# Attention with GpSimd's masks, a table of value sums, packed reciprocals, a third odd buffer, and the value sums between a pair's fourth and fifth score

## The edit

- The mask on the diagonal is no longer a product of TensorE into the scores; GpSimd sets the masked entries of `probs` to 0 after the exponential (`select`), one instruction for four heads, 256 in all, and the value products of that half wait for it.
- The sums of the values behind a block come out of a table `v_after`. It is made in the projection stage: VectorE sums each block's normalised rows, GpSimd adds the sums up from the end, TensorE projects them. GpSimd's `sum_later` and half of the products in `behind` go; VectorE adds the table's column in four instructions of 128 columns.
- The sums of weights have 32 equal rows for each head. One row of each head is spread over 32 partitions by DMA (128x16), VectorE inverts that, and two further DMA stages through a scratch in DRAM bring the reciprocals back to 128x512. The division and the store come later.
- `probs` has three buffers for the odd blocks in place of two.
- The value products of the pair before (`tops`) stand between the fourth and the fifth score of a pair, not at its end; the transposed maxima move from the third to the fifth spot.

```diff
+            pool.wait_ge(x_sums_ready, KC * CHUNKS)
+            pool.memset(of_batch(x_after, SB - 1), 0.0).then_inc(x_after_ready, 1)
+            for k in range(SB - 2, -1, -1):
+                pool.wait_ge(x_after_ready, SB - 1 - k)
+                pool.tensor_tensor(of_batch(x_after, k), of_batch(x_after, k + 1), of_batch(x_sums, k + 1), ALU.add)\
+                    .then_inc(x_after_ready, 1)
...
+                nc.vector.tensor_reduce(x_sums[:, c, bass.ds(n * RT, RT)], ps_t[:, c % 2].rearrange("p (r t) -> p r t", t=P),
+                                        AX.X, ALU.add).then_inc(x_sums_ready, 1)
...
+            dve.wait_ge(sums_projected, 1)
+            nc.vector.tensor_copy(v_after[:, :, :], ps_t[:, 0, 0:GROUPS * B * SB].rearrange("p (g k) -> p g k", g=GROUPS))\
+                .then_inc(v_after_ready, 1)
+            dve.wait_ge(v_after_ready, 1)
...
+            pe.wait_ge(x_after_ready, SB)
+            for g in range(GROUPS):
+                for c in range(KC):
+                    last = nc.tensor.matmul(ps_t[:, 0, g * B * SB:(g + 1) * B * SB], w_raw[:, 2, c, g * P:(g + 1) * P],
+                                            x_after[:, c], start=(c == 0), stop=(c == KC - 1))
+            last.then_inc(sums_projected, 1)
...
-EVENS, ODDS = 3, 2
+EVENS, ODDS = 3, 3
...
-            if q == 2:
+            if q == HG:
...
+    def selected(p, half):
+
+        s = step_at[p]
+        j = 2 * (p - starts[s]) + half - RT * (s % TC)
+        return RT * s + j + 1 if j >= 0 else 0
...
+            def pack(s):
+
+                sp.wait_ge(bottom_read, s + 1)
+                for h in range(HG):
+                    sp.dma_start(packed[h * DH:(h + 1) * DH, :], bottom[h * DH:h * DH + 1, :]).then_inc(packed_loaded, 16)
+
+            def store_inverse(s):
+                sp.wait_ge(packed_inv_ready, s + 1)
+                if s >= 2:
+                    sp.wait_ge(inverse_loaded, 16 * HG * (s - 1))
+                sp.dma_start(inv_scr[s % 2].rearrange("h (p e) -> (h p) e", e=CH // DH), packed_inv[:, :]).then_inc(inv_stored, 16)
+
+            def spread_inverse(s):
+                sp.wait_ge(inv_stored, 16 * (s + 1))
+                if s:
+                    sp.wait_ge(att_lo_ready, s)
+                for h in range(HG):
+                    sp.dma_start(quotient[h * DH:(h + 1) * DH, :], inv_scr[s % 2, h].partition_broadcast(DH))\
+                        .then_inc(inverse_loaded, 16)
...
-                for s in ended(p, 6):
+                for s in ended(p, 8):
                     store(s)
+                for s in ended(p, 5):
+                    spread_inverse(s)
+                for s in ended(p, 4):
+                    store_inverse(s)
+                for s in ended(p, 3):
+                    pack(s)
...
-            def sum_later(g, ks):
-                n = SB - 2
-                for k in ks:
-                    if k == n - 1:
-                        pool.wait_ge(v_loaded[g % 2], 16 * (g // 2 + 1))
-                        if g > 0:
-                            pool.wait_ge(side_ready, BEHINDS[TC * g - 1].number + 1)
-                    else:
-                        pool.wait_ge(v_later_ready, n * g + n - 1 - k)
-                    rest = v_in[:, g % 2, SB - 1] if k == n - 1 else v_later[:, k + 1]
-                    pool.tensor_tensor(v_later[:, k], v_in[:, g % 2, k + 1], rest, ALU.add).then_inc(v_later_ready, 1)
+            def select(p, half):
+
+                w0 = slot(p, half)[4]
+                pool.wait_ge(probs_ready, 2 * HG * p + HG * half + HG)
+                block = probs[:, probs_buffer(p, half), :, w0:w0 + P]
+                pool.affine_select(out=block, in_=block, compare_op=ALU.is_ge, fill=0.0,
+                                   base=0, pattern=[[0, HG], [1, P]], channel_multiplier=-1).then_inc(probs_selected, 1)
...
             def divide(s):
-                pool.wait_ge(inverse_ready, RT * (s + 1))
-                if s:
-                    pool.wait_ge(att_lo_ready, s)
-                pool.tensor_tensor(att[:, :], top[:, s % 2], inverse[:, :], ALU.mult).then_inc(att_ready, 1)
+                pool.wait_ge(inverse_loaded, 16 * HG * (s + 1))
+                pool.wait_ge(top_read, s + 1)
+                pool.tensor_tensor(quotient[:, :], top[:, s % 2], quotient[:, :], ALU.mult).then_inc(att_ready, 1)
...
-            sum_later(0, range(SB - 3, -1, -1))
             for p in range(PAIRS + 1):
-                for s in ended(p, 4):
+                for s in ended(p, 7):
+                    att_low(s)
+                for s in ended(p, 6):
                     divide(s)
-                for s in ended(p, 5):
-                    att_low(s)
+                if p < PAIRS:
+                    for half in range(2):
+                        if selected(p, half):
+                            select(p, half)
                 if p:
                     add_pair(p - 1)
                 for s in begun(p, 1):
                     count_later(s)
-                for lag in range(2, 7):
-                    for s in begun(p, lag):
-                        if s % TC == TC - 1 and s + 1 < STEPS_:
-                            sum_later(s // TC + 1, range(SB - 3 - 3 * (lag - 2), max(-1, SB - 6 - 3 * (lag - 2)), -1))
...
-                nc.vector.tensor_tensor(later_v[:, :], ps_side[:, u.bank], weight0[:, s % 2], ALU.mult)\
-                    .then_inc(side_read, 1)
+                g, c = divmod(s, TC)
+                b, gg = divmod(g, GROUPS)
+                for tb in range(RT):
+                    cols, k = slice(tb * P, (tb + 1) * P), b * SB + RT * c + tb
+                    last = nc.vector.scalar_tensor_tensor(later_v[:, cols], ps_side[:, u.bank, cols], v_after[:, gg, k:k + 1],
+                                                          weight0[:, s % 2, cols], ALU.add, ALU.mult)
+                last.then_inc(side_read, 1)
...
-            def invert(s, piece):
-                cols = slice(P * piece, P * (piece + 1))
-                if piece == 0:
-                    dve.wait_ge(bottom_read, s + 1)
-                    if s:
-                        dve.wait_ge(att_ready, s)
-                nc.vector.reciprocal(inverse[:, cols], bottom[:, cols]).then_inc(inverse_ready, 1)
+            def invert(s):
+                dve.wait_ge(packed_loaded, 16 * HG * (s + 1))
+                if s:
+                    dve.wait_ge(inv_stored, 16 * s)
+                nc.vector.reciprocal(packed_inv[:, :], packed[:, :]).then_inc(packed_inv_ready, 1)
...
-                    for lag, piece in ((3, 0), (4, 2)):
-                        for s in ended(p, lag):
-                            if q in (3, 7):
-                                invert(s, piece + q // 4)
+                    if q == HG:
+                        for s in ended(p, 4):
+                            invert(s)
...
-                masked = j >= RT * c
                 if p == starts[s] and half == 0 and h == 0:
                     pe.wait_ge(nm_stored, 64 * (s + 1))
                 if n >= BANKS:
                     pe.wait_ge(probs_ready, n - BANKS + 1)
-                last = nc.tensor.matmul(ps_scores[:, n % BANKS, w0:CH], k_stack[0:STACK, par, h, j * P:(j + 1) * P],
-                                        q_stack[0:STACK, c, h, w0:CH], start=True, stop=not masked)
-                if masked:
-                    last = nc.tensor.matmul(ps_scores[:, n % BANKS, w0:w0 + P], ident_b[:, :], mask_kq[:, :],
-                                            start=False, stop=True)
-                last.then_inc(scores_ready, 1)
+                nc.tensor.matmul(ps_scores[:, n % BANKS, w0:CH], k_stack[0:STACK, par, h, j * P:(j + 1) * P],
+                                 q_stack[0:STACK, c, h, w0:CH], start=True, stop=True).then_inc(scores_ready, 1)
...
-                pe.wait_ge(v_later_ready, (SB - 2) * (g + 1))
                 for tb in range(RT):
-                    k = RT * c + tb
-                    out = ps_side[:, u.bank, tb * P:(tb + 1) * P]
-                    last = nc.tensor.matmul(out, v_in[:, g % 2, k], later[:, :], start=True, stop=(k == SB - 1))
-                    if k < SB - 1:
-                        rest = v_in[:, g % 2, SB - 1] if k == SB - 2 else v_later[:, k]
-                        last = nc.tensor.matmul(out, rest, ones[:, :], start=False, stop=True)
+                    last = nc.tensor.matmul(ps_side[:, u.bank, tb * P:(tb + 1) * P], v_in[:, g % 2, RT * c + tb], later[:, :],
+                                            start=True, stop=True)
...
+                if selected(p, half):
+                    pe.wait_ge(probs_selected, selected(p, half))
...
-                if p >= 1:
-                    tops(p - 1, 0)
-                    tops(p - 1, 1)
+                    if q == HG - 1 and p >= 1:
+                        tops(p - 1, 0)
+                        tops(p - 1, 1)
```

(89 more changed lines are left out.)

3 lines of the change are left out of this document (removed).

## What the kernel has to compute

```python
def _layernorm(x, axis=-1, eps=1e-05):
    m = jnp.mean(x, axis=axis, keepdims=True)
    v = jnp.var(x, axis=axis, keepdims=True)
    return (x - m) / jnp.sqrt(v + eps)
...
    def _L0_attn_ref(x, Wq, Wk, Wv, Wo):
        HEADS = 16
        B, T, _ = x.shape
        H = HEADS
        Dh = Wq.shape[1] // H
        q = (x @ Wq).reshape(B, T, H, Dh)
        k = (x @ Wk).reshape(B, T, H, Dh)
        v = (x @ Wv).reshape(B, T, H, Dh)
        scores = jnp.einsum('bthd,bshd->bhts', q, k)
        mask = jnp.tril(jnp.ones((T, T), dtype=scores.dtype))
        scores = scores * mask
        attn = jax.nn.softmax(scores / T ** 0.5, axis=-1)
        out = jnp.einsum('bhts,bshd->bthd', attn, v).reshape(B, T, H * Dh)
        return out @ Wo
...
    x = L0_attn_x
    x = x + _L0_attn_ref(_layernorm(x, axis=-1), L0_attn_Wq, L0_attn_Wk, L0_attn_Wv, L0_attn_Wo)
    x = x + _L0_ffn_ref(_layernorm(x, axis=-1), ...)
```

## Baseline

| what | before |
|---|---|
| median of 3 runs (lowest to highest) | 3582.18 us (3576.63 to 3584.45) |
| profiled execution, its time / its span | 3577.98 us / 3576.3 us |
| TensorE matmul busy, share of the span | 3336.5 us, 93% |
| VectorE busy | 2358.2 us, 66% |
| GpSimd busy | 1981.0 us, 55% |
| ScalarE busy | 1545.9 us, 43% |
| L828 PE, product with the mask, x1024 | 237.9 us busy, 232 ns each |
| L735 VectorE, reciprocal of 128x128, x256 | 241.3 us busy, 945 ns each |
| L628 GpSimd, sum of a pair's blocks, x640 | 1227.4 us busy, 1938 ns each |

### Profiler output for the unedited kernel

How to read it: one execution, slowest core, us unless ns; L and a number is a source line. 1 busy time by engine, 2 the same in 40 slices (tenths; PEclk the granted TensorE clock), 3 DMA queues, 4 the chain that set the end, 5 groups by cost and what they waited for, 6 DMA issues and landing times. The chain is left out here.

```text
span 3576.3 us, 54629 instructions
## 1 busy us (share of the span) xinstructions
PE 3336.5 (93%) x19692; PEld 2034.9 (57%) x19692; DVE 2358.2 (66%) x5244; ACT 1545.9 (43%) x3153; POOL 1981.0 (55%) x1480
## 2 busy tenths in 40 slices
PE   7999998999999999999999999999999998589997
PEld 6888885455455555555555555555555553158886
DVE  4333244767777677776777767777677772248888
ACT  2222221455555555555555555555555554011111
POOL 0000003375675666666666666666666666049999
PEclk9999997999999999999999999999999999799999
DMA  4445456223213232132322323223222200535452
GB/s 179 178 180 190 176 189 168 48 58 76 72 43 78 58 76 66 50 78 58 75 64 52 78 58 75 61 55 78 58 72 59 55 28 16 180 136 177 156 183 89
DMA packets 211293, 341.80 MB, mean 96 GB/s; under 512 B 19636, under 2 KB 56500, under 8 KB 210536
## 3 DMA queue, kind: packets, MB, share of 16 engines
q1 hardware_dynamic: 211048, 338.61, 31.9%
HBM read 202.23 MB, written 134.23 MB: 94 GB/s over the span
## 5 line engine op out<-in xcount | busy, mean ns | idle before, releaser
L773 ACT ACTIVATE probs<-ps_scores 128x512 f32<-128x512 f32 (+3 forms) x2560 | 1241.1, 535 | 1106.5 <-PE ps_scores L825 505.5
L628 POOL TENSOR_TENSOR probs<-probs 128x1024 f32<-128x1024 f32 (+2 forms) x640 | 1227.4, 1938 | 608.1 <-PE ps_top L883 608.1
L681 DVE TENSOR_REDUCE maxima<-ps_side 128x1 f32<-128x512 f32 x1536 | 988.5, 678 | 296.0 <-PE ps_side L846 294.4
L846 PE MATMUL ps_side<-k_stack,q_stack 96*128 96x512 f32 (+3 forms) x2560 | 1074.4, 425 | 94.2 <-DVE maxima L681 53.2
L825 PE MATMUL ps_scores<-q_stack,k_stack 98*128 98x512 f32 (+3 forms) x2560 | 979.5, 389 | 14.8 <-ACT probs L773 13.5
L825 PEld LDWEIGHTS ps_scores<-q_stack,k_stack 98*128 98x128 f32 x2560 | 486.3, 190 | 340.2 <-issue 176.7
L846 PEld LDWEIGHTS ps_side<-k_stack,q_stack 96*128 96x128 f32 x2560 | 498.9, 195 | 311.9 <-DVE maxima L681 171.4
L678 DVE CUSTOM_DVE_ANT_0 ps_side<-ps_side,mask_qk 128x128 f32<-128x128 f32 (+3 forms) x1024 | 494.7, 494 | 155.8 <-PE ps_side L846 154.7
L883 PE MATMUL ps_top<-probs,v_in 128*32 128x512 f32 (+3 forms) x5120 | 541.9, 541 | 0.0
L894 PE MATMUL ps_bottom<-probs,ones 128*32 128x512 f32 (+1 forms) x2560 | 308.0, 553 | 2.4 <-POOL probs L628 2.4
L147 POOL TENSOR_TENSOR var_eps<-moments,eps 128x4 f32<-128x4 f32 x16 | 3.2, 200 | 497.7 <-DVE moments L166 497.7
(11 more groups left out here) (163 smaller groups left out, 4046.9 us busy)
## 6 DMA issues: line engine op xcount, KB each, us to landing
qk_scr<-qk_out SPq DMA_DIRECT2D x128, 512.0 KB, 2.8
q_stack<-qk_scr SPq DMA_DIRECT2D x192, 256.0 KB, 5.0
k_stack<-qk_scr SPq DMA_DIRECT2D x192, 256.0 KB, 4.9
x_in<-in_L_attn_x SPq DMA_DIRECT2D x32, 1024.0 KB, 9.7
att_scr<-att_out SPq DMA_DIRECT2D x64, 512.0 KB, 3.1
attT<-att_scr SPq DMA_DIRECT2D x32, 1024.0 KB, 8.0
v_scr<-v_out SPq DMA_DIRECT2D x64, 256.0 KB, 2.0
v_in<-v_scr SPq DMA_DIRECT2D x16, 1024.0 KB, 8.0
```

What stands on the lines that cost most here:

```text
L628: pool.tensor_tensor(probs[:, one, hs, w0:CH], probs[:, one, hs, w0:CH], probs[:, other, hs, w0:CH], ALU.add).then_inc(pair_summed, 1)
L681: nc.vector.tensor_reduce(to, scores, AX.X, ALU.max).then_inc(side_read, 1)
L773: nc.scalar.activation(probs[:, probs_buffer(p, half), h, w0:CH], ps_scores[:, n % BANKS, w0:CH], ACT.Exp, scale=SCALE).then_inc(probs_rea ...
L846: nc.tensor.matmul(ps_side[:, u.bank, 0:width], q_stack[0:QK_ROWS, c, h, tb * P:(tb + 1) * P], k_stack[0:QK_ROWS, par, h, sc * CH:sc * CH ...
```

## Expected

The prediction took TensorE to bound the attention and summed 3582 - 51 - 55 - 70 + 25 + 3 = 3434 us. It predicted 3430 us, with a range of 3355 to 3510 us.

## Timing with the edit

Faster: a run takes 3.6% less time than it did.

The changed kernel takes 3448.89 us (median of 4, 3446.72 to 3451.63), the kernel before 3579.4 us beside it: a ratio of 0.9635, with a 95% interval of 0.9618 to 0.9652, or 131 us less. The profiled execution took 3449.57 us, with a span of 3447.8 us.

What follows compares the result with a forecast made beforehand.

Steps and rivals of the forecast that it cites:

- TensorE's own work and its idle time count: Attention: TensorE bounds it, busy 476.28 us in 500, so its own work and 114 us of idle time over the stage count.
- Reciprocals and the middle of a pair, 70 us: Attention: VectorE loses 241 us of reciprocals and catches up during mid-pair value products; 70 us off TensorE's 114 us idle time.
- Masks 51 us: Scores on the diagonal: 1024 mask products removed from TensorE, each holding up the next by about 0.05 us; 51 us saved.
- products with ones 55 us: Value sums: products with ones removed from TensorE, 60 steps with about four, each holding up the next 0.23 us; 55 us saved.
- GpSimd late on the diagonal, 25 us lost: Diagonal: GpSimd's select stands ahead of the previous pair's sum, delaying sums of weights 0.2 us in 128 pairs; 25 us lost.
- The tail of the projection, 3 us: Projection stage: it gets a short tail, adding some 3 us.

## Review

### Why the prediction was right

**The direction and the range were right; that the sum came so near was luck, for its errors cancelled.** The prediction was 3430 us in a range of 3355 to 3510, the time 3448.89 us. The main cause of the gain is the reciprocals: put into the kernel before alone, the packed reciprocals with their later division took it from 3579.52 to 3488.08 us, 91 of the 131 us. Most of that is VectorE's queue: in the pairs of blocks in which a step's reciprocals stood, 68 us went ahead of side products, which wait for a bank that VectorE frees. The rest can be laid out as a chain of kernels, each with its ratio to the kernel before and the difference in us of 3579:

| kernel | ratio | difference |
|---|---|---|
| before | 1 | |
| with packed reciprocals alone | 0.9744 | -92 us |
| also masks on GpSimd, table of value sums, third buffer | 0.9594 | -54 us |
| also value products in the middle of a pair | 0.9536 | -21 us |
| also transposed maxima at the fifth spot: the whole change | 0.9635 | +35 us |

The sizes hold for this order of steps; a part is worth something else beside other parts: the value products in the middle bring 21 us here and 8 us with the transposed maxima at the fifth spot.

**"TensorE's own work and its idle time count": right as a frame.** But TensorE was busy for 476.28 us in a stretch of 500 before and for 476.81 us after, so the 24 us of idle time in 500 that the prediction meant to shrink were as many after. The packed reciprocals alone raised the busy time to 489.55 us; the other moves brought new waits.

**Reciprocals and the middle of a pair, 70 us: mis-sized, 113 us measured** (92 and 21). The prediction took 70 us off TensorE's 114 us of idle time for the reciprocals that leave VectorE and for the value products in the middle of a pair. It was right that VectorE's reciprocals stand ahead of maxima which TensorE needs. It was too low to size the gain by idle time: with the packed reciprocals alone TensorE's idle time fell from 23.72 to 10.45 us in 500, some 66 us over the attention, and the gain was 91 us. Products overlap, so that part of a wait is hidden in the durations of busy products: at one such wait the next product started 0.80 us after the one before it where 0.24 us is usual, and 0.40 us of that counted as idle. Counted from one first score to the next, the pairs with two reciprocals shrank by 0.3 to 1.06 us and of the twelve others of a group one by 0.53 us while the rest changed by at most 0.19 us, which makes about 0.33 us of TensorE for each reciprocal of 0.945 us (5.31 us over 16), the later division included, or 0.27 us by the 68 us ahead of side products alone.

**Masks 51 us and products with ones 55 us: too high, 54 us measured for both** when they were left out together beside the packed reciprocals, the third buffer with them, which made no difference when it was taken out (3448.5 against 3448.89 us). With the masks alone put back into the changed kernel it took 55 us more, as the estimate of 0.05 us each says. With the value sums alone put back (two odd buffers on both sides) it took 21 us more and not 55. That step failed: it took the 0.23 us between two starts for what would be saved. The products with ones did take 50 us by their starts, but without them TensorE got to the next bank sooner and waited there for VectorE, which now reads the value sums in four instructions of 344 ns in place of one of 692 ns; that wait was 22.6 us where it is 2.5 us with the sums put back.

**GpSimd late on the diagonal, 25 us lost: hardly so.** The prediction feared that the selects hold up GpSimd's sums of a pair, and with them TensorE's sums of weights. TensorE's sums of weights waited 9.8 us for GpSimd in the whole kernel. A select took 634 ns, where the prediction had 0.6 us. The danger was real, for another reason than the selects' own time: with the reciprocals and the division put back at their old place in the changed kernel, it took 3586.87 us, and with the division one pair later 3464.42 us. A division that waits at the head of GpSimd's queue holds up the selects and sums behind it. This is also why the later division belongs to the change as much as the packing: with it, 241 us of reciprocals cost 16 us, because they then fall to spots right around the value products and the sums of weights, in which VectorE's maxima have a pause. That last reason was argued from their places, not isolated. In the order of the kernel before, packing and later division were not parted by a run. But there TensorE's sums of weights waited only 2.4 us for GpSimd, and of the 96 us by which the packing and the later division shortened the attention, 68 us went ahead of side products, which wait for VectorE. So at most some 28 us are left for GpSimd's queue in that order, by this estimate.

**The transposed maxima: not in the sum at all, 35 to 40 us lost.** The prediction passed over this move of one line. With it undone, the kernel took 3408.88 us, the fastest of all that ran. VectorE waits 101.6 us in 56 steps for ScalarE's copy at the fifth spot and 33.9 us at the third. That is one cause and not the whole: with the value products at the end of a pair this wait is 31.6 us at the fifth spot and 41.0 us at the third, and the fifth spot still costs 26 us (3456.4 against 3430.41 us), of which the cause stays open. Against the forecast the terms thus came to 43 us more gain, 52 us less gain, 25 us of loss that did not come and 35 us of loss that was left out: 19 us slower in all. From the sum of 3434 us, with a kernel before of 3579 us in place of 3582, that makes 3450 us.

**The tail of the projection, 3 us: small as foreseen.** The first score starts at 616.5 us where it was 615.1. At the other end, the way from the last sum of weights to the end grew from 545.6 to 551.4 us, which fits the three DMA stages behind the last step: with the packed reciprocals alone it was 551.2 us, and with the reciprocals put back into the changed kernel 546.8 us.

### What to carry to other kernels

Work on an engine that isn't the bottleneck is not free where it stands in a queue between the bottleneck's own consumers: 0.945 us of VectorE ahead of a maximum cost about 0.3 us of TensorE, 256 times, although VectorE was idle for a quarter of the time. So first look where an instruction that waits, or that is long, stands in its engine's order; moving a division by one pair was worth 122 us here, and a transposition by two spots 35. And price a removed product by what stands behind it: if the next product needs a bank that another engine is still reading, its time turns into a wait.

### What was not expected of the hardware

TensorE's clock reacted to short waits. In the run with the reciprocals and the division at their old places, TensorE waited at the sums of weights 61 times between 800 and 2880 us, for up to 1.6 us, and the mean granted clock of its profiled execution was 0.957 against 0.980 after. In the records the clock has two levels, 2.4 and 1.2 GHz, and at the lower one eight products of the sums of weights took 1.93 us, where 1.06 us is usual. One such wait, of 1.62 us, ended at 2187.98 us; the granted clock, the third figure from the end of these lines, was halved from 2189.0 us on:

```profile
2170.00:2189.00 19.00, 15.33 (x96) 7.65 (x94) 16.59 (x31) 8.94 (x21) 14.69 (x10) 1.00 0.51 133
2189.00:2199.20 10.20, 9.88 (x41) 5.91 (x41) 5.04 (x11) 5.68 (x10) 8.21 (x8) 0.50 0.37 101
```

In all, the clock was at the lower level for 306 us in this execution and for 141 us in that of the changed kernel. So 153 us against 71 us of full speed were lost, and up to 82 of the 150 us by which this execution was longer (3599.38 against 3449.57 us) went by the clock and not by the waits themselves; up to, since part of it falls into idle time. The ten executions of this run agree: the shortest, 3573.26 us, had a mean clock of 0.969, the longest 0.957. The Trainium skill, "TensorE: Matmul & The Clock Gate", section "HAM oscillation — how this bites in real kernels", tells of a matmul kernel whose clock falls again in every tile, because TensorE waits for a DMA. The trace agrees that recurring waits bring the clock down, with 0.957 against 0.980; here they were waits for GpSimd and not for DMA.
